# Segment sums with the edge rows as stationary operand instead of the one-hot

### What is the reference?

```python
summed = segment_sum(edge_attr, dst, n)              # 212500 x 128 -> 12500 x 128
cnt    = segment_sum(ones(E), dst, n)
agg    = summed / maximum(cnt, 1)[:, None]
h      = concatenate([relu(layernorm(x)), agg], 1) @ W1 + b1
h      = layernorm(h) * gamma + beta
x      = x + (where(h >= 0, h, prelu_a * h) @ W2 + b2)
h      = relu(layernorm(x))
norm   = deg_inv_sqrt[src] * deg_inv_sqrt[dst]
out    = x + segment_sum(h[src] * norm[:, None], dst, n)
```

### What was edited?

In stage one the operands of the sums change places: the upper and lower rows (128 edges by 128 features) are loaded as weights, and the one-hot (56 columns) streams. The result comes out with features on partitions, so the copy to SBUF and the two transposes are gone, and VectorE adds the window straight from the accumulating bank, at a lag of 3 turns where it was 6. The counts, which were a column of ones in the split rows, come from six further matmuls a group with two columns of ones as stationary operand. The split rows lose their two extra columns.

```diff
--- before.py
+++ after.py
@@ -36,8 +36,6 @@
 W = 56
 RING = 6
 SPLIT = 4
-FW = 4
-SW = P + 2
 NT = 2
 POS = 12
 STEP_AT = (0, 6)
@@ -100,11 +98,11 @@
         acc = sums_cnt[:, 0]
         cnt = sums_cnt[0:1, 1]
         rows = sb("rows", [P, RING, T, P])
-        split = sb("split", [P, SPLIT, 2, T, SW], F32R)
+        split = sb("split", [P, SPLIT, 2, T, P], F32R)
         hot = sb("hot", [P, SPLIT, T, W], F32R)
         local = sb("local", [P, NC * R, T])
         source = sb("source", [P, NC * R, T], I32)
-        fw = sb("fw", [W, FW, SW])
+        ones_r = sb("ones_r", [P, 2], F32R)
         first = sb("first", [P, R])
         need_i = sb("need_i", [P, R], I32)
         need = sb("need", [P, R])
@@ -205,7 +203,6 @@
         s_lo_d = sem("lower_ready_dve")
         s_lo_p = sem("lower_ready_pool")
         s_sum = sem("group_summed")
-        s_fw = sem("group_copied")
         s_index = sem("index_ready")
 
         s_gd = [sem(f"general{l}_dst_in") for l in range(2)]
@@ -417,8 +414,8 @@
             def lower(i, p):
                 g = i * POS + p
                 pool.wait_ge(s_hi, g + 1)
-                pool.tensor_tensor(split[:, p % SPLIT, 1, SUB_DVE:T, 0:P], rows[:, p % RING, SUB_DVE:T],
-                                   split[:, p % SPLIT, 0, SUB_DVE:T, 0:P].bitcast(F32), ALU.subtract).then_inc(s_lo_p, 1)
+                pool.tensor_tensor(split[:, p % SPLIT, 1, SUB_DVE:T], rows[:, p % RING, SUB_DVE:T],
+                                   split[:, p % SPLIT, 0, SUB_DVE:T].bitcast(F32), ALU.subtract).then_inc(s_lo_p, 1)
 
             def move_agg(S, i, s):
 
@@ -490,13 +487,7 @@
                 g = i * POS + p
                 act.wait_ge(s_rows[0][p % RING], (i * (POS // RING) + p // RING) * 16 + (16 * LAST_DMAS if isinstance(g, int) and g == NG - 1 else 16))
                 wait(act, s_sum, g - SPLIT + 1)
-                act.copy(split[:, p % SPLIT, 0, :, 0:P], rows[:, p % RING]).then_inc(s_hi, 1)
-
-            def copy_sums(i, p):
-                g = i * POS + p
-                act.wait_ge(s_sum, g + 1)
-                wait(act, s_win[0], g - FW + 1)
-                act.copy(fw[:, p % FW], p_sum[p % 2][0:W, 0:SW]).then_inc(s_fw, 1)
+                act.copy(split[:, p % SPLIT, 0], rows[:, p % RING]).then_inc(s_hi, 1)
 
             def x_sd(S, i, s):
                 k = 2 * i + s
@@ -566,7 +557,7 @@
             act.wait_ge(s_ones, 1)
             act.activation(sd[:, 0], eps[:, 0:1].to_broadcast([P, NT]), ACT.Sqrt)
             act.wait_ge(s_gbn, 1)
-            run(act, [(3, copy_sums), (0, upper)], step_ops, S1)
+            run(act, [(0, upper)], step_ops, S1)
             with act.If(general(act) > 0):
                 pass_over(act, S1)
                 run(act, [], step_ops, S2)
@@ -627,21 +618,14 @@
                 pe.wait_ge(s_hi, g + 1)
                 pe.wait_ge(s_lo_d, g + 1)
                 pe.wait_ge(s_lo_p, g + 1)
-                wait(pe, s_fw, g - 1)
+                wait(pe, s_add[0], g - 1)
                 for t in range(T):
                     for h in range(2):
-                        last = pe.matmul(p_sum[p % 2][0:W, 0:SW], hot[:, p % SPLIT, t], split[:, p % SPLIT, h, t],
-                                         start=(t == 0 and h == 0), stop=(t == T - 1 and h == 1))
+                        pe.matmul(p_sum[p % 2][:, 0:W], split[:, p % SPLIT, h, t], hot[:, p % SPLIT, t],
+                                  start=(t == 0 and h == 0), stop=(t == T - 1 and h == 1))
+                for t in range(T):
+                    last = pe.matmul(p_sum[p % 2][0:2, CNT_AT:CNT_AT + W], ones_r[:], hot[:, p % SPLIT, t], start=(t == 0), stop=(t == T - 1))
                 last.then_inc(s_sum, 1)
-
-            def turn_window(i, p):
-
-                g = i * POS + p
-                pe.wait_ge(s_fw, g + 1)
-                wait(pe, s_add[0], g - 1)
-                pe.nop(nofuse=True)
-                pe.transpose(p_wins[p % 2][:, 0:W], fw[:, p % FW, 0:P], ident[0:W, 0:W])
-                pe.transpose(p_wins[p % 2][0:2, CNT_AT:CNT_AT + W], fw[:, p % FW, P:SW], ident[0:W, 0:W]).then_inc(s_win[0], 1)
 
             def turn_h(S, i, s):
                 k = 2 * i + s
@@ -712,7 +696,7 @@
 
             pe.wait_ge(s_gbn, 1)
             pe.wait_ge(s_const, 16 * 7)
-            run(pe, [(5, turn_window), (2, sums)], step_ops, S1)
+            run(pe, [(2, sums)], step_ops, S1)
             with pe.If(general(pe) > 0):
                 general_sums(0)
                 run(pe, [], step_ops, S2)
@@ -789,13 +773,8 @@
             dve.wait_ge(s_turned, 1)
             take_turned(local).then_inc(s_local, 1)
             dve.wait_ge(s_good, 2)
-            for h in range(2):
-                v = split[:].bitcast(F32)[:, :, h, :, P:SW]
-                last = dve.memset(v, 0.0)
-            link(last)
-            for b in range(SPLIT):
-                last = dve.memset(split[:].bitcast(F32)[:, b, 0, :, P:P + 1], 1.0)
-            last.then_inc(s_ones, 1)
+            link(dve.memset(ones_r[:].bitcast(F32), 1.0))
+            dve.sem_inc(s_ones, 1)
             link(dve.tensor_scalar(good[0:1, :], p_win[0:1, 0:1], -1.0, float(E + NG), ALU.mult, ALU.add))
             dve.tensor_scalar(flag[:], good[0:1, :], 1.0, None, ALU.min).then_inc(s_flag, 1)
 
@@ -808,7 +787,7 @@
             dve.wait_ge(s_turned, 2)
             take_turned(source).then_inc(s_source, 1)
             dve.wait_ge(s_source, 1)
-            for w in p_wins:
+            for w in p_sum:
                 dve.memset(w[:, CNT_AT:CNT_AT + W], 0.0)
 
             dve.wait_ge(s_const, 16 * 7)
@@ -836,8 +815,8 @@
             def lower(i, p):
                 g = i * POS + p
                 dve.wait_ge(s_hi, g + 1)
-                dve.tensor_tensor(split[:, p % SPLIT, 1, 0:SUB_DVE, 0:P], rows[:, p % RING, 0:SUB_DVE],
-                                  split[:, p % SPLIT, 0, 0:SUB_DVE, 0:P].bitcast(F32), ALU.subtract).then_inc(s_lo_d, 1)
+                dve.tensor_tensor(split[:, p % SPLIT, 1, 0:SUB_DVE], rows[:, p % RING, 0:SUB_DVE],
+                                  split[:, p % SPLIT, 0, 0:SUB_DVE].bitcast(F32), ALU.subtract).then_inc(s_lo_d, 1)
 
             def load_nodes(count):
 
@@ -856,11 +835,11 @@
                 def f(i, p):
                     g = i * POS + p
                     node = nodes[p]
-                    dve.wait_ge(s_win[layer], g + 1)
+                    dve.wait_ge(s_sum if layer == 0 else s_win[1], g + 1)
                     wait(dve, s_add[layer], g)
                     if layer == 0:
                         place = sums_cnt[:, :, bass.ds(node, W)]
-                        window = p_wins[p % 2][:, 0:2 * CNT_AT].rearrange("p (a w) -> p a w", a=2)[:, :, 0:W]
+                        window = p_sum[p % 2][:, 0:2 * CNT_AT].rearrange("p (a w) -> p a w", a=2)[:, :, 0:W]
                     else:
                         place = acc[:, bass.ds(node, W)]
                         window = p_sum[p % 2][:, 0:W]
@@ -1017,7 +996,7 @@
 
 
             dve.wait_ge(s_acc0, 1)
-            run(dve, [(1, lower), (0, one_hot(0)), (6, load_nodes(3)), (6, add_window(0))], step_ops, S1)
+            run(dve, [(1, lower), (0, one_hot(0)), (3, load_nodes(3)), (3, add_window(0))], step_ops, S1)
             with dve.If(general(dve) > 0):
                 dve.wait_ge(s_add[0], NG)
                 pass_over(dve, S1)
```

### What did one profiled run look like?

One profiled execution on the slowest core, in us unless ns is written; L12 is line 12 of the kernel. 1 busy time (PEld: TensorE's weight loads), 2 busy tenths in 40 slices (PEclk: granted clock), 3 DMA queues, 4 the chain that ended last, 5 costly groups with the idle time before them and its releaser, 6 DMA issues.

```text
span 2907.7 us, 37303 instructions
## 1 busy us (share of the span) xinstructions
PE 1444.6 (50%) x9202; PEld 1274.6 (44%) x9202; DVE 996.2 (34%) x2906; ACT 585.4 (20%) x1568; POOL 2062.7 (71%) x2096
## 2 busy tenths in 40 slices
PE   2888888888933333333333333333333333333333
PEld 2676667767733333333333333333333333333333
DVE  8999999999810010011101111011011110111101
ACT  1666666766700000000000000000000000000000
POOL 5766666666367777777777777777777777777775
PEclk9899999999955555555555555555555555555555
DMA  4666666666322222222222222222222222222222
GB/s 116 196 181 181 185 182 183 185 183 183 101 58 53 60 60 56 60 61 56 60 56 60 60 56 60 56 60 60 56 60 58 57 60 56 60 60 56 60 56 63
DMA packets 174979, 259.39 MB, mean 89 GB/s; under 512 B 36818, under 2 KB 112718, under 8 KB 174729
## 3 DMA queue, kind: packets, MB, share of 16 engines
q1 hardware_dynamic: 120209, 149.01, 17.6%
q0 software_dynamic: 53184, 109.03, 14.3%
q10 hardware_dynamic: 1520, 0.59, 0.1%
HBM read 239.24 MB, written 19.25 MB: 89 GB/s over the span
## 4 chain that ended last, share of the span: by engine, by line
POOL 50%; issue 25%; PE 10%; DVE 9%; DVEq 3%; DMA 1%; POOLq 1%; ACT 0%; SPq 0%; ACTq 0%
POOL rows L462 50%; PE p_sum L633 3%; DVE hot L832 2%; DVEq L848 2%; PE p_sum L728 2%; DVE work L976 2%; DVE sums_cnt L867 1%; PE p_hT L695 1%; PE p_hT L696 1%; PE p_win L643 1%; DVE split L839 1%; DVE need L765 1%; PE p_mT L681 1%; PE p_pre L669 0%; PE p_agg L670 0%
## 5 line engine op out<-in xcount | busy, mean ns | idle before, releaser
L462 POOL DMA_INDIRECT rows<-table,index x1662 | 1572.8, 946 | 534.5 <-issue 506.2
L728 PE MATMUL p_sum<-hot,rows 128*128 128x56 f32 x3324 | 770.8, 421 | 1300.9 <-issue 1125.0
L728 PEld LDWEIGHTS p_sum<-hot,rows 128*128 128x128 f32 x3324 | 729.7, 329 | 1352.0 <-issue 1272.7
L867 DVE TENSOR_TENSOR sums_cnt<-p_sum,sums_cnt 128x56 f32 x277 | 60.0, 217 | 1529.9 <-PE p_sum L728 1515.0
L420 POOL TENSOR_TENSOR split<-rows,split 128x512 fp32r<-128x512 f32 x277 | 357.3, 1291 | 274.7 <-ACT split L493 272.0
L583 ACT COPY index<-source 128x6 int32 (+1 forms) x277 | 51.5, 195 | 1569.1 <-DMA rows<-table,index 1566.1
L832 DVE TENSOR_TENSOR hot<-local,iota 128x336 fp32r<-128x336 f32 x554 | 326.8, 590 | 6.6 <-DMA x_dram<-x 3.9
L633 PE MATMUL p_sum<-split,hot 128*56 128x130 f32 x3324 | 289.8, 243 | 16.9 <-POOL split L420 9.1
L633 PEld LDWEIGHTS p_sum<-split,hot 128*56 128x56 f32 x3324 | 248.1, 143 | 53.8 <-issue 39.2
L493 ACT CAST split<-rows 128x768 fp32r<-128x768 f32 x277 | 230.6, 833 | 46.3 <-DVE w2n L823 46.3
L839 DVE TENSOR_TENSOR split<-rows,split 128x256 fp32r<-128x256 f32 x277 | 193.0, 697 | 1.5 <-ACT split L493 1.5
(11 more groups left out here) (120 smaller groups left out, 1489.3 us busy)
## 6 DMA issues: line engine op xcount, KB each, us to landing
rows<-in_edge_attr_dram SPq DMA_DIRECT2D x276, 384.0 KB, 3.3
rows<-table,index POOLq DMA_INDIRECT x1662, 2.5
work<-in_x_dram SPq DMA_DIRECT2D x96, 128.0 KB, 2.9
table<-h SPq DMA_DIRECT2D x49, 128.0 KB, 3.0
x_dram<-x SPq DMA_DIRECT2D x49, 128.0 KB, 2.9
work<-x_dram SPq DMA_DIRECT2D x49, 128.0 KB, 2.6
out_dram<-x SPq DMA_DIRECT2D x48, 128.0 KB
work<-in_dst_dram SPq DMA_DIRECT2D x1, 828.0 KB
```

Source lines behind the costliest of these rows:

```text
L462: pool.indirect_dma_start(rows[:, slot, t], None, table, bass.IndirectOffsetOnAxis(ap=index[:, slot, t:t + 1], axis=0)).then_inc(s_rows[1] ...
L728: last = pe.matmul(p_sum[p % 2][:, 0:W], rows[:, p % RING, t], hot[:, p % SPLIT, t].bitcast(F32), start=(t == 0), stop=(t == T - 1))
L867: dve.tensor_tensor(place, window, place, ALU.add).then_inc(s_add[layer], 1)
```

### What were the times without the change?

| | before |
|---|---|
| time, median of 3 (lowest, highest) | 2910.09 us (2909.96, 2913.36) |
| span of the profiled execution | 2907.7 us |
| TensorE matmul busy | 1444.6 us (50%) |
| TensorE weight load busy | 1274.6 us (44%) |
| VectorE busy | 996.2 us (34%) |
| ScalarE busy | 585.4 us (20%) |
| GpSimd busy | 2062.7 us (71%) |
| granted TensorE clock, by slices | 0.8 to 0.9 of full in stage one, 0.5 in stage two |

### Did it help?

Run time went up by 16.4%.

| | before | after |
|---|---|---|
| median, us | 2910.03 (4 runs) | 3387.34 (4 runs) |
| ratio after to before, 95% interval | | 1.164 [1.1624, 1.1657] |
| span of the profiled execution, us | 2907.7 | 3385.8 |
| last sum matmul of stage one starts, us | 757.3 | 1234.2 |

What follows compares the result with a forecast made beforehand. VectorE was taken to bound stage one, its three instructions unchanged (zero), with about 3 us of idle time removable; a gain of 1%, or 4 us, came from earlier casts and shifted overlap. Predicted 2903 us, range 2880 to 2955.

Steps and rivals of the forecast that it cites:

- That VectorE sets the pace of stage one: Stage one, about 70 to 790 us: VectorE is busy 199.08 of 200 us and sets the period, about 2.6 us a group.
- That tiny VectorE instructions stretch beside GpSimd's: Stage one's groups: tiny VectorE instructions lengthen by waiting beside GpSimd's own subtraction, which takes 1,305 ns a group.
- That ScalarE's copy and TensorE's transposes are off the path: Stage one: removing 0.25 us of transposes a group and ScalarE's window copy gains nothing directly, as neither sets the end.
- The gain forecast from an earlier cast and a shifted overlap with GpSimd: Stage one: ScalarE's casts come earlier, GpSimd follows, its overlap with VectorE shifts; a gain of 1%, or 4 us.
- About 0.9 us for the twelve sums: TensorE in stage one: twelve sums with rows stationary, each loading 128 columns and streaming 56, against 0.95 us before.
- the upper bound at the full clock: TensorE's twelve sums: stage two's twelve f32 pairs take 2.78 us at half clock, so at most 1.4 us at full.
- The six counts, put at 0.25 us: TensorE in stage one: six count matmuls a group add perhaps 0.25 us.
- That the clock stays where it is: TensorE in stage one: unwritten assumption; the sums were priced at the full clock, with no term for a change of clock.
- TensorE was to stay near 1.2 us a group: Stage one: TensorE's need stays near today's 1.2 us a group, under VectorE's period, of which 0.35 us was left.
- The forecast's own way to a loss: Stage one: weight loads at stage two's cost need 1.65 us a group, some 0.15 us times 277: 2950 us; slower 0.33.

### Why was the prediction wrong?

The main cause is TensorE's clock. With 128 columns loaded and 56 streamed in each sum, TensorE runs through stage one at the lower level (0.50 granted in the run with a burst, with the same durations), and a group takes it 4.41 us where VectorE's period was 2.61 us; 1.80 us times 277 groups is 499 us, near the 477 us measured (the first groups have no network beside them). With four times the columns streamed, and loads, casts and counts as they were, the clock stayed up (1.00 from 300 to 700 us) and the kernel took 2916.12 us instead of 3387.34. With the changed work left as it was and a burst of 40 matmuls put ahead of stage one, the clock was up at first (twelve sums in 1.34 us), fell after four groups (2.56 us), and the kernel took 3389.45 us: it is the mix of work and not the start that keeps it low. The changed kernel's own end of stage one agrees: within 4 us of the last sums and counts, with the network's matmuls alone and TensorE busy for 20.00 of 20 us (1240 to 1260), pairs of the network's matmuls stand 0.22 us apart instead of 0.43: the clock is up.

- **That VectorE sets the pace of stage one** was right for the kernel before (199.08 of 200 us busy), and it holds for the changed work with the clock up: 200.00 of 200 us with 224 columns streamed. That tiny VectorE instructions stretch beside GpSimd's shows in the trace before: the 128x2 instruction of line 926 takes 145 ns at its shortest and 1159 ns at its longest, and the one at 504.33 us takes 1.15 us and ends at 505.48, with GpSimd's subtraction at 505.47.
- **That ScalarE's copy and TensorE's transposes are off the path** was right as far as it could be seen. Their removal bought nothing that a run shows: with the clock up the kernel was 0.2% slower than before, 1.002 [1.001, 1.0029]. That run has the slow loads in it too, so a gain smaller than their cost is not ruled out. The gain forecast from an earlier cast and a shifted overlap with GpSimd did not come; it was put at 1%, or 4 us, which do not agree, as 1% of stage one's 700 us is 7 us.
- **About 0.9 us for the twelve sums** was the mis-sized term. They took 1.34 us at the upper level (56 columns, in the first groups behind the burst) and 2.57 us at the lower, from the first start to the next instruction; the 0.95 us of before is a duration and is 0.79 us when counted so. Stage two's sums, twelve instructions in 2.78 us at the lower level, had given 1.4 us as the upper bound at the full clock; I argued the bound down because float32r streams once where f32 streams twice. The traces show an f32 matmul as two instructions and a float32r matmul as one: the twelve of stage two are six matmuls. An f32 instruction of 256 columns takes 215 ns in the trace before (two from 505.13 to 505.56 us), one of float32r with 224 columns 118 ns. But the stream does not set the pace of these matmuls: at the upper level twelve sums took 1.34 us with 56 columns and 1.41 us with 224. What is the same in both, and the same in stage two's f32 matmuls (2.58 us for twelve, 1526.00 to 1528.58 us of the trace before), is a load of 128 columns of four bytes: 112 to 118 ns at the upper level, 214 to 215 ns at the lower. The six counts, put at 0.25 us, took 0.16 us at the upper level and 0.28 us at the lower.
- **That the clock stays where it is** was the step that failed, and it was not even written as one: every term of the sum was taken at the full clock, so TensorE was to stay near 1.2 us a group of sums and counts, under VectorE's period. At the lower level these took 2.84 us, the network's matmuls beside them took twice as long as at the upper level (0.43 us a pair against 0.22), and the group came to 4.41 us. The forecast's own way to a loss (slow loads use up TensorE's slack, 2950 us) had about the right load price and the wrong end, since it too was reckoned at full clock: 1.65 us a group of sums and counts was forecast there, 1.50 us was measured behind the burst (two groups' starts, 65.51 and 67.01 us), and with the clock held up the kernel was 7 us slower than before (2916.12 against 2909.31 us) and not 40.
- **The warning that was there.** The granted clock of the kernel before was 0.90 in stage one (500 to 700 us) and 0.50 in stage two (1500 to 1800 us), so it was not the same for all that TensorE was given to do, and the change took most of the streaming away: twelve times 130 columns a group became twelve times 56 and six times 56. I put the clock's two levels into the price of one row and not into the kernel.

How much of the 4.41 us belongs to the clock alone: at the lower level the changed group has 2.84 us of sums and counts (65.14 to 67.98 us of its trace, two groups with no network between them), so about 1.57 us a group of network. The old sums and transposes took 1.85 us a group at that level (72.02 to 73.87 us of the trace before); with the same network the old kernel would have needed some 3.4 us at the lower clock, by that estimate, so more than VectorE's 2.61 too. At the upper level the changed group would need some 2.3 us, 1.50 us of sums and counts and half of 1.57 us of network, and would fit. By these estimates old and new kernel alike need the upper level; only the old one gets there. At the lower level the old kernel streams 1560 columns of sums in 1.48 us (twelve matmuls of 130, 79.43 to 80.91 us), the changed one 672 in 2.57 us, and in the old one the clock rises again near 64, 81 and 98 us of its trace (twelve sums by their records 1.54 us at 62.71 us and 0.94 at 64.43, 1.55 at 79.43 and 0.95 at 81.27, 1.55 at 96.80 and 0.94 at 98.52); the second time in rows (busy times of the engines, then the granted clock, the DMA share and GB/s):

```profile
75.00:80.00 5.00, 5.00 (x39) 4.03 (x38) 5.00 (x10) 2.83 (x6) 3.21 (x3) 0.50 0.79 196
80.00:85.00 5.00, 3.42 (x38) 2.69 (x36) 5.00 (x10) 3.34 (x8) 3.88 (x4) 0.88 0.80 217
```

That the number of streamed columns is what decided is shown for this kernel (56: low throughout, by its durations, and 0.50 from 80 to 1230 us in the run with a burst; 112: up and down between 0.50 and 1.00, 0.91 from 300 to 500 us; 224: up almost throughout, 0.97 from 70 to 300 us and 1.00 from 300 to 700; loads and numbers of instructions equal, and one run each with 112 columns and with the burst). What the chip measures inside to choose the level was not tried. Nor was it settled where the last 0.2% of the run with 224 columns goes.

### What carries over to other kernels?

Swapping stationary and moving operand keeps the arithmetic but trades streamed columns for loaded ones: a short moving side pays a full load each time, as it did here (112 ns for 56 columns at the upper level, where 130 columns on a load of 56 had taken 66), and may also pay with the clock for every other matmul beside it (here 0.43 us a pair instead of 0.22). Before such a swap, work out TensorE's need at both of the levels that its traces show; if it fits only at the upper one, the clock is a term of the forecast, and a burst ahead need not hold it: here it lasted for four groups. When an untouched matmul changes its duration between two traces, look at the clock before anything else.

### What did the runs show of the hardware?

- TensorE was busy without a gap and stayed at the lower level: behind the burst for 1150.00 of 1150 us at a granted clock of 0.50 (80 to 1230 us), after a fall at about 67 us (twelve sums in 1.34 us ahead of it, in 2.56 us behind) with TensorE busy for 7.00 of the 7 us ahead of it. The changed kernel shows the same durations, busy for 200.00 of 200 us.
- Streaming more cost less: 224 columns a sum instead of 56, of which 168 are thrown away, took 471 us off the kernel.
- A granted clock of 1.00 may be no record at all: the changed kernel's profile shows it from 0 us on, ahead of the first matmul, and also where the durations are those of the lower level. Durations of a known matmul tell the level (here 0.43 us or 0.22 us from pair to pair).
